# Softmax chain reordered in three attention passes, router logits computed inside two norms

**Profile.** One profiled execution on the slowest core, in us unless ns is written; L12 is line 12 of the kernel. 1 busy time (PEld: TensorE's weight loads), 2 busy tenths in 40 slices (PEclk: granted clock), 3 DMA queues, 4 the chain that ended last, 5 costly groups with the idle time before them and its releaser, 6 DMA issues. The chain is left out here.

```text
span 6696.8 us, 90430 instructions
## 1 busy us (share of the span) xinstructions
PE 4284.9 (64%) x16771; PEld 3118.6 (47%) x16772; DVE 3318.1 (50%) x7834; ACT 827.6 (12%) x2019; POOL 3481.7 (52%) x3600
## 2 busy tenths in 40 slices
PE   1455566635666764556665379999971556667679
PEld 1333444423444443334443168888860344445435
DVE  6366666556566665656666521111126444444545
ACT  0200000020000002000000223322220000001322
POOL 3577777567777747777773060000016777774000
PEclk9777788867777887778887589999985778888789
DMA  5443333243333334333333241222225333333011
GB/s 184 126 111 106 106 106 106 71 140 106 106 106 106 106 90 121 106 106 106 106 106 89 77 132 38 64 64 51 65 67 152 105 105 105 105 105 97 1 46 44
DMA packets 485970, 642.49 MB, mean 96 GB/s; under 512 B 243204, under 2 KB 366208, under 8 KB 484096
## 3 DMA queue, kind: packets, MB, share of 16 engines
q0 software_dynamic: 175472, 478.82, 25.6%
q1 hardware_dynamic: 300880, 155.42, 8.3%
q10 hardware_dynamic: 9552, 7.61, 0.4%
HBM read 544.09 MB, written 97.86 MB: 96 GB/s over the span
## 5 line engine op out<-in xcount | busy, mean ns | idle before, releaser
L942 POOL DMA_INDIRECT rows<-table,ix x2352 | 2264.3, 963 | 741.5 <-issue 686.7
L1203 PE MATMUL acc<-rows,hot 128*128 x5856 | 1623.1, 435 | 227.2 <-DVE hot L1050 170.0
L1203 PEld LDWEIGHTS acc<-rows,hot 128*128 128x128 f32 x5856 | 1165.6, 212 | 640.9 <-issue 425.5
L1050 DVE TENSOR_TENSOR hot<-lanes,drel 128x256 f32<-128x256 f32 x1464 | 609.6, 422 | 580.0 <-PE acc L1203 577.3
L1249 POOL DMA_INDIRECT rows<-emb,ix x784 | 743.3, 948 | 261.2 <-issue 231.3
L1371 PE MATMUL acc<-rows,hot 128*128 x1952 | 571.1, 454 | 331.3 <-DVE hot L1292 312.3
L1044 DVE TENSOR_TENSOR rows<-rows,pw 128x1024 f32<-128x1024 f32 x588 | 711.2, 1210 | 0.0
L1371 PEld LDWEIGHTS acc<-rows,hot 128*128 128x128 f32 x1952 | 421.5, 228 | 463.7 <-issue 391.9
L1929 PE MATMUL p<-xt,w 128*128 128x256 f32 x2496 | 553.2, 380 | 26.1 <-DVE xt L1976 26.1
L1940 PE MATMUL p<-w,xT 128*128 128x256 f32 x2496 | 551.4, 379 | 0.0
L1929 PEld LDWEIGHTS p<-xt,w 128*128 128x128 f32 x2496 | 475.4, 190 | 91.0 <-issue 26.2
(11 more groups left out here) (394 smaller groups left out, 4166.2 us busy)
## 6 DMA issues: line engine op xcount, KB each, us to landing
rows<-table,ix POOLq DMA_INDIRECT x2352, 2.8
xg<-slots_in SPq DMA_DIRECT2D x632, 32.0 KB
slots_out<-ys SPq DMA_DIRECT2D x78, 256.0 KB
table<-hs SPq DMA_DIRECT2D x147, 130.0 KB, 2.0
own_row<-table SPq DMA_DIRECT2D x21, 896.0 KB, 11.3
slots_in<-zsp SPq DMA_DIRECT2D x9, 1664.0 KB, 22.2
xin<-in_x POOLq DMA_DIRECT2D x14, 896.0 KB, 5.6
rows<-emb,ix POOLq DMA_INDIRECT x784, 2.7
```

What stands on the lines that cost most here:

```text
L942: pool.indirect_dma_start(rows[:, h * GB + k, 0:RW], None, table, bass.IndirectOffsetOnAxis(ap=ix[:, h, k:k + 1], axis=0)).then_inc(landed ...
L1050: v.tensor_tensor(hot[j][:, :, :], lanes[:, :, :].to_broadcast([P, 2, P]), c.drel[:, ds(q * W + j * 2, 2)].rearrange("p (k o) -> p k o", o ...
L1203: ins = nc.tensor.matmul(A, hot[j][:, k, :], four[:, j * 2 + k, :], start=False, stop=False, skip_group_check=True)
```

**Timings so far.**

| what | value |
|---|---|
| median of 3 runs | 6690.58 us (6688.31 to 6698.25) |
| the profiled execution | 6698.42 us, span 6696.8 us |
| attention passes | 288.2 to 1335.7, 1444.8 to 2492.8, 2601.6 to 3646.4 us |
| second norm, router of 8 | 3717.9 to 3805.4, 3813.0 to 3870.1 us |
| gelu experts | 3883.1 to 4982.5 us |
| edge pass | 5136.9 to 6143.9 us |
| fourth norm, router of 4 | 6263.8 to 6338.7, 6340.1 to 6408.6 us |
| relu experts | 6409.9 to 6691.0 us |

**Computes.**

```python
x = x + gat(layernorm(x))          # three attention layers, 4 heads of 64
x = x + moe_gelu(layernorm(x))     # shared expert + 2 of 8 experts by x @ Wr
x = x + mix(layernorm(x))          # weighted sum over edges, two 256x256 products
x = x + moe_relu(layernorm(x))     # shared MLP + 2 of 4 experts by x @ gW + gb
# one attention layer:
h = (x @ W).reshape(n, 4, 64)
e = leaky_relu(al_s[src] + al_d[dst], 0.2)
ee = exp(e - segment_max(e, dst)[dst])
out = segment_sum(ee / segment_sum(ee, dst)[dst] * h[src], dst) + b
# router: softmax of the logits, the two best experts and their weights
```

**Change tried.** In the attention passes DVE's order changes within a group. `differ` with its wait for `kept` moves from ahead of `shut` to behind the first two scans; `scale_sums` with its wait for `scaled` moves from behind these scans to behind `fore` and `back`; the selection matrices of the group's first step are made before the wait for `paid`, ahead of the weights' copy and of `weigh(h, 0)`, instead of behind it and `index_put`.

In the two norms ahead of the routers PE computes the logits of each tile as soon as ACT has copied it: the turned tile is now the weights side and the 8 or 4 columns of `wr` or `gw` the moving one, so that the logits come out with nodes on the partitions, in one PSUM tile that lives until the router. PE's program there is written out over all tiles, without a loop. The router loses its PE part and its loop. The bias is loaded as a row, broadcast to all partitions, and added in one operation. `wr` is loaded before the norm.

```diff
@@ norm_stage, PE, after the initial sem_inc's
+                    if route is not None:
+                        wr, logits = route
+                        for t in range(NT + 1):
+                            if t < NT:
+                                pe.wait_ge(normed, t + 1)
+                                pe.wait_ge(kept, t // UT * UT + ring2(t % UT))
+                                for h in range(2):
+                                    ins = nc.tensor.transpose(pT[t % UT % 2][:, h, :],
+                                                              xs[:, t % UT, h * P:(h + 1) * P], c.ident[:, :])
+                                ins.then_inc(turned, 1)
+                            if t:
+                                m = t - 1
+                                pe.wait_ge(kept, UT + m + 1)
+                                for h in range(2):
+                                    nc.tensor.matmul(logits[:, m, :], outs["sbuf"][:, h, m * P:(m + 1) * P], wr[:, h, :],
+                                                     start=(h == 0), stop=(h == 1))
+                        return
@@ attention_pass, DVE
                                       ).then_inc(picked, 1)
-                        dve.wait_ge(kept, m + low + 2)
-                        differ(before)
                         linked(v.tensor_copy(shut[:, :], flat(c.penT[:, 1, ds(m), :])))
                         dve.wait_ge(turned, m + 1)
                         linked(v.tensor_tensor(x[:, :], pS[:, :], flat(c.dT[:, ds(m), :]), ALU.add))
...
                         v.tensor_tensor_scan(top[:, ::-1], shut[:, ::-1], up[:, ::-1], -BIG, ALU.add, ALU.max
                                              ).then_inc(ended, 1)
-                        dve.wait_ge(scaled, m + 1)
-                        scale_sums(before)
+                        dve.wait_ge(kept, m + low + 2)
+                        differ(before)
                         dve.wait_ge(rowed, m + 1)
...
                                              ALU.add, ALU.max).then_inc(rkept, 1)
+                        dve.wait_ge(scaled, m + 1)
+                        scale_sums(before)
                         scale_old()
                         dve.wait_ge(carried, m + 3)
...
                         v.tensor_copy(old[:, :], flat(accs[:, ds(low), :])).then_inc(saved, 1)
+                        hots(m * GP + low)
                         dve.wait_ge(paid, m + 1)
...
                         for l in range(GP - 1):
                             if l:
                                 weigh(h, l)
-                            hots(m * GP + low + l)
+                                hots(m * GP + low + l)
@@ router: the PE block and DVE's loop go, instead of them
+                if gbias is None:
+                    ch.link(v.tensor_copy(logits[:, :, 0:E], pG[:, :, :]))
+                else:
+                    ch.link(v.tensor_tensor(logits[:, :, 0:E], pG[:, :, :], gbias[:, :, :].to_broadcast([P, NT, E]),
+                                            ALU.add))
@@ program
-                    norm_stage(nc, kit, c, a, X, "input", {"sbuf": xT, "rows": slots_in, "rows_sb": rows}, "both")
                     loads(nc, kit, [(wr[:, :, :], a["L0_ffn_Wr"].rearrange("(k p) e -> p k e", p=P))])
-                    router(nc, kit, c, xT, wr, E0, None, pick, w1, w2, None)
+                    with kit.stage() as route:
+                        pG = route.ps("pG", [P, NT, E0])
+                        norm_stage(nc, kit, c, a, X, "input", {"sbuf": xT, "rows": slots_in, "rows_sb": rows}, "both",
+                                   (wr, pG))
+                        router(nc, kit, c, pG, E0, None, pick, w1, w2, None)
...
-                    (gb[:, :], a["L1_ffn_gb"])])
+                    (gb[:, 0, :], a["L1_ffn_gb"].rearrange("e o -> o e").to_broadcast([P, E1]))])
```

More of the change, by code:

```diff
@@ L461, in first_terms, with norm_stage @@
                                    c.logit[:, t, H:2 * H], None, bounds_check=EP - 1, oob_is_err=False)
-def norm_stage(nc, kit, c, a, X, add, outs, want):
+def norm_stage(nc, kit, c, a, X, add, outs, want, route=None):
     project, turn = want == "project", want != "rows"
@@ L1629, in _, with router @@
                                              accum_out=outs["sumsq"][:, m:m + 1]).then_inc(squared, 1)
-def router(nc, kit, c, xT, wr, E, gbias, at_f, w1, w2, gate):
+def router(nc, kit, c, pG, E, gbias, at_f, w1, w2, gate):
     with kit.stage() as st:
         sb, ps, sem = st.sb, st.ps, st.sem
-        lt = sb("lt", [E, UT * P])
         logits = sb("logits", [P, NT, 8])
@@ L1648, in router @@
         hit = sb("hit", [P, NT, 8])
[L1649 to L1652, removed]
+        own, asked, given = sem("own"), sem("asked"), sem("given")
         with nc.Block() as block:
[L1654 to L1668, removed]
             @block.vector
@@ L1674, in _ @@
                 dve.wait_ge(own, 1)
[L1676 to L1689, removed]
                 ch = Chain(dve, own)
                 ch.n = 1
-                dve.wait_ge(put, NB + 1)
+                if gbias is None:
[3 more added lines that the diff above has]
+                                            ALU.add))
                 for t in range(NT):
@@ L2330, in program @@
             gate = rest.sb("gate", [P, NT, E1])
-            gw, gb = rest.sb("gw", [P, 2, E1]), rest.sb("gb", [E1, 1])
+            gw, gb = rest.sb("gw", [P, 2, E1]), rest.sb("gb", [P, 1, E1])
             with kit.stage() as st:
@@ L2366, in program @@
                 inverse_norms(nc, kit, sumsq)
[L2367 to L2370, removed]
+                with kit.stage() as route:
+                    pG = route.ps("pG", [P, NT, E1])
+                    norm_stage(nc, kit, c, a, X, "scaled", {"sbuf": xT, "adds": rows, "scale": sumsq}, "turned",
+                               (gw, pG))
+                    router(nc, kit, c, pG, E1, gb, route.sb("pick", [P, NT, 2]), route.sb("w1", [P, NT, 1]),
+                           route.sb("w2", [P, NT, 1]), gate)
             experts_relu(nc, kit, c, a, xT, gate, X, out)
```

**Forecast.** Each stage was taken as bound by its own path: POOL's gathers in most attention groups, the DVE-PE-ACT chain in late ones, DVE in norms, ping-pong in routers. -90.6 + 6 + 3.6 = -81.0 us gave 6610, range 6592 to 6632.

**Effect.** Run time went down by 1.3%.

The changed kernel takes 6601.27 us (median of 4 runs, 6600.05 to 6604.68). Beside it on the same chip the kernel before took 6691.28; the ratio is 0.9865, 95% interval 0.9848 to 0.9882, so about -90 us (-102 to -79). The prediction was 6610 in a range of 6592 to 6632, from terms that sum to -81. The profiled execution took 6604.68 us, its span is 6603.0.

The account below looks back on a forecast made before the run.

Parts of the forecast that it names:

- the attention part: Attention passes: -1.28, give-back, pass-one load wait and early rows over 19 late groups sum to +3.6 us.
- Routers, memset to MAX8: Both routers: stretch from memset to first MAX8 shrinks from 41.91 and 50.60 us to about 1, saving 90.6.
- take its 7.8 us above the median off both sides: Total: profiled run lay 7.8 us above the median 6690.58; same difference taken off forecast, profiled 6617.4 to median 6609.6.
- Norms: Norms ahead of routers: added PE matmuls stay hidden under DVE's 10.11 us batches; only tails show, +3 each, +6 us.
- PE as the pace: Rival, norms: PE takes 1.7 us per tile, 11.9 against 10.11 per batch, +25 us, total 6635; chance 0.07.
- 0.45 us per record: Rival, norms: each PE record costs 0.45 us, 17.2 per batch, +99 in place of +6, about 6703; chance 0.02.
- Logits first, front: Last six or seven groups of each attention pass: logits' addition starts earlier, no longer behind `differ`; -1.28 us per group.
- Given back between addition and `carry`: Late attention groups: `differ` and `scale_sums` now lengthen the stretch from logits' addition to `carry`, 3.50 to 4.3 us, +0.85.
- The table load in pass one: First attention pass: ACT's 1.28 us load before exp loses its cover, DVE waits another 1.0 us per late group.
- Selection rows first: Late attention groups: early selection rows delay the weights' copy and `weigh`, so PE's first matmul starts +0.25 us later.
- Groups 2 to 22 stay at 35.25: Attention passes: POOL's gathers pace these groups, DVE has 5.6 us slack, so they stay at 35.25 us each.
- The rival in which the attention edit works as its order says: Attention passes: scales and selection rows fall in real gaps, -12 us instead of +3.6, total 6594; chance 0.14.

Follow-up runs that it names:

- router_only: Router and norm edits alone, with the attention passes of the kernel before: 6612.11 us, ratio 0.9885 to the kernel before.
- order_only: Kernel before, with only `differ` moved behind the scans and `scale_sums` behind `fore` and `back`, selection rows as before: 6665.97 us, ratio 0.9970.
- delay192: Kernel before, with a DVE memset of 192 unused PSUM columns ahead of `merge`: ratio 1.0023 to the kernel before, +15 us.
- att_only: The three attention edits alone, with all else of the kernel before: 6679.14 us, ratio 0.9987 to the kernel before.
- the delay kernels: Three kernels with a memset of unused PSUM columns ahead of `merge`: 192 or 384 on the kernel before (1.0023, 1.0046), 192 on the changed one (0.9888).
- delay384: Kernel before, with a DVE memset of 384 unused PSUM columns ahead of `merge`: 6719.93 us, ratio 1.0046 to the kernel before.

**Why the prediction was right, step by step.**

The time was right within 9 us, but partly because errors cancelled: the routers and norms were put at -84.6 and gave -77, the attention part at +3.6 and gave -9.

- **Routers, memset to MAX8, -90.6: right in the traces, for the kernel perhaps too high by some 7 us.** The two stretches became 1.02 and 0.82 us, predicted 1.0 and 0.95. But `router_only` gave -77 (-87 to -67), predicted -84.6 with the norms, which the interval just takes in. The loops that vanished do not always take 41.91 and 50.60 us. Windows over these two stretches in the kernel before (length, busy times, granted clock, share and rate of DMA):

```profile
3813.14:3855.05 41.91, 31.25 (x105) 8.57 (x105) 9.90 (x23) 1.13 (x1) 0.00 (x0) 0.87 0.00 0
6340.26:6390.86 50.60, 39.06 (x105) 9.15 (x105) 10.54 (x23) 1.13 (x1) 0.00 (x0) 0.74 0.00 0
```

and over the same stretches in `order_only`, whose routers are those of before:

```profile
3784.46:3822.77 38.31, 27.66 (x105) 8.18 (x105) 9.90 (x22) 1.13 (x1) 0.00 (x0) 0.95 0.00 0
6307.31:6354.70 47.39, 35.89 (x105) 8.85 (x105) 10.53 (x22) 1.13 (x1) 0.00 (x0) 0.79 0.00 0
```

  The same 105 records go faster, since the granted clock is 0.95 and 0.79 in place of 0.87 and 0.74. The clock stands at its upper or lower level (2.4 or 1.2 GHz) at different points of the loop in different executions. Over the eight traces with these routers the first loop takes 38.3 to 39.5 us or 41.9 to 43.0, the second 47.4 to 47.6 or 50.6 to 50.7. The profile that the prediction had was of an execution with both long, up to 6.8 us more than in others. The step that is in doubt is to take its 7.8 us above the median off both sides: by these traces much of them belonged to work that the change removes. That the loops make the difference between run and run is not shown, since only one execution of each kernel has a trace; `delay192`'s had both loops long and lay 2 us under the median of its kernel.
- **Norms, +6: right in the sum** (fourth +4.8, second with the moved load +1.5, each predicted +3). The record was priced at 0.18 us, it took 0.213; a tile 1.17 us against 1.25 to 1.3. DVE kept the pace at 10.13 us. Of the rivals, PE as the pace and 0.45 us per record are both refuted. The price that follows from the Trainium skill (TensorE: Matmul & The Clock Gate, LDWEIGHTS), which gives columns over 1.2, here 107 ns per load and so an estimated 0.43 us per tile, is half of what four records take here, 0.85 us; the granted clock was at the lower of its two levels (1.2 GHz), 0.50 in this window from `xs` to `xs` of the kernel after:

```profile
6273.15:6283.28 10.13, 8.72 (x43) 8.26 (x43) 8.38 (x29) 2.85 (x9) 0.00 (x0) 0.50 0.00 0
```

- **Logits first, front, -1.28 per late group: right.** 1.34 in group 23 of pass one. **Given back between addition and `carry`, +0.85: right**, 0.73.
- **The table load in pass one, another +1.0: wrong.** The step took the load to wait for `differed`, since it stands ahead of exp and fitted in just there. In the profile after it starts 1.23 us after ACT's copy before it, 1.7 us before `differ` ends. Only the activation waits. It costs nothing, and pass one, predicted to lose 5.8 us, gained 3.8; its last six picks lie 37.2 us apart, predicted 38.1. The drain of about 1.38 us that the Trainium skill gives for a load that switches to another set of functions (ScalarE: Activation LUTs, What ACT_TABLE_LOAD costs) was not seen either: exp starts 0.44 us after the load ends and 0.03 after `differ` does.
- **Selection rows first, +0.25: right in sign and place, too small.** PE's first record comes 0.37 to 0.42 us later after `less`, but the interval grows by 0.74, by two means that the step left out: the second step's rows come 0.37 us later too and everything behind them, and the slack is used up a group earlier. Over the 84 groups it is +12 us measured, against 19 x 0.25 = +4.8.
- **Groups 2 to 22 stay at 35.25: wrong**, 35.04 to 35.13. The step was that POOL's pace is its own. It is not: one DVE addition held up a gather in 52 of the 84 groups of the kernel before.

The attention part so came to -9 where +3.6 was predicted: -7 to -10 from the pace over 60 groups (`att_only` and the kernel after), and about 0 in the late groups, where the order's gain and the early rows' cost cancel. The rival in which the attention edit works as its order says had -12 for it, which is nearer, but by another way, and for half of the edit the opposite is shown.

Not settled: the 1.3 us that is spread over other stages and the 2.3 us ahead of the first pass, which are within what two executions differ by: the first gather of the first pass starts at 286.5 to 291.2 us over the 13 traces.

**What to carry to other kernels.**

Split an edit that does two things, also when its net is small: here -20 and +12 were hidden in -9, and the better kernel is the one with half of the edit. Before counting a loop's time as saved, ask what it is in several executions: one in which the granted clock moves differs by 3 to 4 us from profile to profile. Where one engine paces a stage, look at the spread of its instructions, not at their mean: a median of 947 ns with some 40 of 784 over 1000 says that something else holds it up, and that moving the other engine's work by 0.2 us will move the pace.

**What the hardware showed that was not expected.**

A gather that POOL issues (0.94 us) is held up by some DVE instructions that are already running when it starts and run on to about 0.2 us into it; it then ends a fixed time after that instruction does, 0.82 us for the addition of `merge`. The addition of two SBUF tiles of 128 x 260 did it in all 414 cases in which it began between 0.25 us ahead of the gather's start and 0.20 us behind it; with one operand moved to PSUM, in none of 67. This agrees with the rule of the Trainium skill (SBUF — State Buffer, Who interferes with whom) that an instruction with two SBUF inputs takes the read port that DVE shares with GpSimd, and contends with a GpSimd instruction that reads SBUF; the gather reads its indices there, but that this is the read which waits is inferred. The same section says that a `tensor_tensor` did not stall such a DMA; here it did, by up to 0.47 us in these 414 cases.

Two SBUF operands are neither needed nor enough. The plain copy to `old`, with one operand, holds up a gather too when it meets its start. The timeline of the kernel after:

```profile
832.20 0.30 DVE L1121 COPY old<-accs 128x264 f32 x1 [0.15 <-DVE accs L1055]
832.27 1.04 POOL L959 DMA_INDIRECT rows<-table,ix  x1 [0.30 <-issue]
```

Over all 13 traces it was so in 45 of 45 cases in which this save (or the maximum in its place) began 0.05 us or more ahead of the gather and ended over 0.2 us into it, and in 0 of 45 in which it began behind the gather's start and lay over the same moment. The order of the two starts tells other instructions apart as well: the scan `top<-shut,up` lengthened 160 of 168 gathers when it began 0.05 us or more ahead, 0 of 255 when it began behind; the subtraction `less` 0 of 109 when it began behind. So my offset of 0.2 us says only how long the instruction has to last. The scan `up<-penT,carry,x`, ahead of the start by as much, did it in only 118 of 313 cases; that is open, and so are the additions that begin behind the gather's start: 75 of 75 up to 0.20 us lengthened it, 72 of them behind a memset of the delay kernels.

The selection matrices (`lanes` in PSUM) lay over the moment 6104 times and the weighings (`pw` in PSUM) 7130 times, and only 5 and 0 of these gathers were lengthened. That fits the kernel's choice to hold `lanes`, `pw` and `scale` in PSUM; what POOL would do if they lay in SBUF no run shows. In `delay384`, whose DVE had 0.38 us more to do per group, on an unused PSUM tile alone, POOL's 2352 gathers took 2283.3 us in all in place of 2264.3.
